# Selective scan on eight cores: even pairs with drives made in turned layout, odd pairs with rows by DMA

## What was changed

Pairs alternate. For an even ("turned") pair, delta times u is transposed once per direction by TensorE; ScalarE scales it by B, block by block, with B as the per-partition scale (the first pair is shared with VectorE); TensorE transposes the result back into PSUM, where the scan reads it as the drive. Its decay lies in SBUF, and its C product is made by GpSimd. For an odd pair GpSimd makes the drives, the decay lies in PSUM (the same banks), and VectorE makes the C products from P_c. The B rows of odd pairs and the C rows of even pairs are no longer spread by TensorE: B and C are stored to DRAM once per layer and loaded back, one row broadcast over 64 partitions, into three SBUF slots. The result of a scan is multiplied in place. Both layers' entry weights are loaded at the start, and the second layer's prepared products move to the first layer. Many semaphores are merged.

```diff
+        results = prod4[:, 0:2, :], prod4[:, 2:4, :], state
+        spread_decays, kept_decays = (P_m[:], P_b[:]), (drive[:, 0, :], drive[:, 1, :])
...
+                def load_rows(i):                       # SyncE
+                    load, j = t * LOADS + i, i - 1 if i % 2 else i + 1
...
+                    if load >= 3:
+                        sp.wait_ge(*used(load - 3))
+                    for q, rows in enumerate((lower, upper)):
+                        row = bc_store[t, kk // 2, 2 * NS * (i % 2) + NS * (kk % 2) + q * MS + m, :]
+                        sp.dma_start(slots[load % 3][rows], row.unsqueeze(0).broadcast_to([DH, L])).then_inc(
+                            slot_in[load % 3].sem, 16)
...
+                def drives(j):                          # GpSimd
...
+                    pool.wait_ge(*landed(load))
+                    for dh in range(2):
...
+                        if pair >= 2:
+                            pool.wait_ge(scanned.sem, n - 3)
+                        nc.gpsimd.tensor_tensor(drives_of[dh], (du_high if dh else du_low)[:, kk % 2, :],
+                                                slots[load % 3], ALU.mult).then_inc(drive_out.sem, 1)
+
+                def times_c(j):
...
+                    pool.wait_ge(*landed(load))
+                    for dh in range(2):
+                        pool.wait_ge(scanned.sem, 2 * pair + dh + 1)
+                        last = nc.gpsimd.tensor_tensor(place(pair, dh), place(pair, dh), slots[load % 3], ALU.mult)
+                    last.then_inc(pool_multiplied.sem, 1)
+
+                drives(1)
+                for j in TURNED:
+                    kk, m = divmod(j, MS)
+                    if m == MS // 2 and kk + 1 < KD:
                         delta_u(kk + 1)
+                    times_c(j)
+                    if j + 3 < PAIRS:
+                        drives(j + 3)
...
+                def scale_du(pair, blocks):             # ScalarE
...
+                    for b in blocks:
+                        for q in range(2):
+                            n = b * 2 * NS + NS * (kk % 2) + q * MS + m
+                            last = nc.scalar.activation(
+                                turned_part(b, q), du_block(b),
+                                ACT.Identity, scale=b_turned[:, kk // 2, n:n + 1])
+                    last.then_inc(scaled.sem, 1)
...
+                for j in TURNED:
...
+                    def next_drive():
+                        if m == MS - 2:
+                            act.wait_ge(du_mm.sem, du_mm.at(t, kk + 3))
+                            nc.scalar.copy(du_turned, image(P_c[:])).then_inc(du_act.sem, 1)
+                            act.wait_ge(du_act.sem, du_act.at(t, kk + 2))
+                        act.wait_ge(drive_turned.sem, nth_unit(2 * (first + j) + 1))
+                        scale_du(first + j + 2, range(TB))
+
+                    if j and j + 2 < PAIRS:
+                        next_drive()
...
+                    decay_of(j + 1, 0)
...
+                    decay_of(j + 1, 1)
...
+                    if j + 2 < PAIRS:
+                        decay_of(j + 2, 0)
+                        decay_of(j + 2, 1)
...
+                    if j == 2:
+                        softplus_rest()
+                        take_b(1)
...
-                for n in range(first, end):             # VectorE
-                    kk, i = divmod(n - first, 2 * MS)
-                    scan(slice(None, None, -1) if ORDER[kk] >= 2 else slice(None), n)
-                    if n > first:
-                        times_c(n - 1)
...
+                    decay, drive = (kept, spread) if pair % 2 == 0 else (spread, drives_of[dh])
...
+                for j in TURNED:
+                    back = slice(None, None, -1) if ORDER[j // MS] >= 2 else slice(None)
+                    for dh in range(2):
+                        scan(back, first + j, dh)
...
+                    for dh in range(2):
+                        scan(back, first + j + 1, dh)
+                    times_c(first + j + 1, 0).then_inc(multiplied.sem, 1)
+                    if j + 2 < PAIRS:
+                        times_c(first + j + 1, 1).then_inc(multiplied.sem, 1)
...
+                def turn_drive(pair, dh):               # TensorE
+                    for b in range(TB):
+                        last = nc.tensor.transpose((P_m, P_b)[dh][:, b * 128:b * 128 + 128],
+                                                   turned_drive[:, dh, b * 128:b * 128 + 128], sw("ident"))
+                    last.then_inc(drive_turned.sem, 1)
...
+                for j in TURNED:
+                    pair, (kk, m) = first + j, divmod(j, MS)
+                    if j + 2 < PAIRS:
+                        pe.wait_ge(scaled.sem, nth_pair(pair + 2))
+                        for dh in range(2):
+                            pe.wait_ge(scanned.sem, 2 * pair + dh + 3)
+                            turn_drive(pair + 2, dh)
...
+                    pe.wait_ge(pool_multiplied.sem, nth_pair(pair))
+                    add_up(pair, 0)
+                    add_up(pair, 1)
+                    keep_pace(j)
...
+                    pe.wait_ge(multiplied.sem, nth_unit(2 * pair + 3))
+                    add_up(pair + 1, 0)
+                    add_up(pair + 1, 1)
+                    keep_pace(j + 1)
+                    if m == MS // 2 and kk + 1 < KD:
+                        pe.wait_ge(du_pool.sem, du_pool.at(t, kk + 1))
+                        turn_du(kk + 1, P_c, range(TB))
+                        pe.wait_ge(du_act.sem, du_act.at(t, kk + 2))
...
+                    spread_c(pair + 3)
```

More of the change, by code:

```diff
@@ L49, with nth_unit, nth_pair @@
 BLOCKS = (1, 3, 2, 0)
+LOADS = PAIRS
+TURNED = tuple(range(0, PAIRS, 2))
+def nth_unit(n):
+    pair, dh = divmod(n, 2)
+    t, j = divmod(pair, PAIRS)
+    return t * PAIRS + j // 2 * 2 + dh + 1
+def nth_pair(pair):
+    t, j = divmod(pair, PAIRS)
+    return t * (PAIRS // 2) + j // 2 + 1
 def columns(spec):
@@ L117, in program @@
         pick_bc = sb("pick_bc", [128, 2 * MS, 128], F32R)
+        bc_rows = sb("bc_rows", [128, L])
+        bc_store = nc.dram_tensor("bc_store", (LAYERS, 2, 4 * NS, L), F32, kind="Internal").ap()
+        b_turned = sb("b_turned", [128, 2, TB * 2 * NS])
         def lw(layer, name, a=0, n=None):
             at, rows, cols, row0 = (ENTRY if name in ENTRY else LAYER)[name]
-            table = EW if name in ENTRY else LW[layer]
+            table = (EW if name in ENTRY else LW)[layer]
             return table[row0:row0 + rows, at + a:at + (cols if n is None else a + n)]
@@ L162, in program @@
         nrm, sq, rs = nrm_buf[:], drive[:, 0, :], drive[:, 1, :]
[L163 removed]
+        drives_of = fourth[:, 1, :], nrm_buf[:]
         next_sq, next_rs = b_all[:, 0, :], b_all[:, 1, :]
@@ L211, in program, with place, turned_part, du_block @@
         tap_banks = [P[:, part] for part in halves for P in (P_b, P_c)]
-        states = state[:, 0, :], state[:, 1, :], fourth[:, 0, :]
-        decays = P_m[:], fourth[:, 3, :]
+        results = prod4[:, 0:2, :], prod4[:, 2:4, :], state
+        spread_decays, kept_decays = (P_m[:], P_b[:]), (drive[:, 0, :], drive[:, 1, :])
         quarters = [slice(h * HALF // 2, (h + 1) * HALF // 2) for h in range(2)]
         eighths = [slice(h * MINE // 2, (h + 1) * MINE // 2) for h in range(2)]
+        def place(pair, dh):
+            return results[2 if pair % 2 else pair // 2 % 2][:, dh, :]
+        def turned_part(b, q):
+            at = b * 128 + q * DH
+            return turned_drive[:, :, at:at + DH].rearrange("p h (r c) -> p h r c", c=HW)
+        def du_block(b):
+            rows = 128 // HW
+            return du_turned[:, b * rows:(b + 1) * rows].rearrange("p (h r) c -> p h r c", h=2)
         def image(ap):
@@ L269, in program, with landed, used @@
         delta_out = flag("delta_out", KD + 1)
[L270 to L282, removed]
+        du_dve, du_pool = flag("du_dve", 2), flag("du_pool", KD - 1)
+        b_mm, b_out = flag("b_mm", 2), flag("b_out", 2)
+        du_mm, du_act, du_half = flag("du_mm", KD + 1), flag("du_act", KD), flag("du_half")
+        scaled, scaled_half, drive_turned = flag("scaled", PAIRS // 2), flag("scaled_half"), flag("drive_turned", PAIRS)
+        c_mm, slot_in = flag("c_mm", PAIRS // 2), [flag(f"slot_in_{i}") for i in range(3)]
+        pool_multiplied = flag("pool_multiplied", PAIRS // 2)
+        exp_out, scanned, summed = (flag(n, UNITS) for n in ("exp_out", "scanned", "summed"))
+        multiplied, drive_out = flag("multiplied", PAIRS), flag("drive_out", PAIRS)
+        def landed(load):
+            return slot_in[load % 3].sem, 32 * (load // 3 + 1)
+        def used(load):
+            t, i = divmod(load, LOADS)
+            pair = t * PAIRS + (i - 1 if i % 2 else i + 1)
+            return (pool_multiplied.sem, nth_pair(pair)) if i % 2 else (drive_out.sem, nth_unit(2 * pair + 1))
         y_out = flag("y_out", 3)
@@ L302, in program @@
```

(181 more changed lines are left out.)

430 lines of the change are left out of this document (195 added, 235 removed).

## The computation

```python
# x: (4, 64, 32, 32); two blocks of this kind, then five smaller layers
def step(h, inp):                      # over L = 1024 positions
    ut, dt, bt, ct = inp               # K = 4 directions, Di = 128, N = 16 states
    dA = jnp.exp(dt[..., None] * A)
    h = dA * h + dt[..., None] * bt[:, :, None, :] * ut[..., None]
    y = jnp.sum(h * ct[:, :, None, :], axis=-1)
    return (h, y)
...
delta = jax.nn.softplus(dts + dt_proj_b[None, :, :, None])
A = -jnp.exp(A_log).reshape(K, D_INNER, D_STATE)
out_y = _selective_scan(xs, delta, A, Bs, Cs, Ds.reshape(K, D_INNER))
...
# then: span convolution, softmax attention, top-2 experts, additive attention, top-6 lattice
```

## Where the time went without the edit

| what | value |
|---|---|
| time, median of 3 runs | 796.72 us (795.83 to 797.17) |
| the profiled execution, its own time | 795.5 us |
| its span, slowest core (all cores) | 793.5 us (788.3 to 793.5) |
| busy VectorE | 638.2 us (80%) |
| busy TensorE, matmuls | 598.4 us (75%) |
| busy GpSimd | 434.1 us (55%) |
| busy ScalarE | 416.1 us (52%) |
| bytes moved by DMA | 21.29 MB |

### Profiler output for the unedited kernel

The page is one execution under the profiler, slowest core; times in us unless marked ns, Lnnn a source line. Parts: engine busy times, 40 slices in busy tenths (PEclk is TensorE's granted clock), DMA queues, the critical chain, the costliest instruction groups (busy, mean ns, idle before and its releaser), DMA issues. The chain is left out here.

```text
span 793.5 us, 6498 instructions; the slowest of 8 cores (788.3 to 793.5 us)
## 1 busy us (share of the span) xinstructions
PE 598.4 (75%) x2311; PEld 254.0 (32%) x2311; DVE 638.2 (80%) x619; ACT 416.1 (52%) x451; POOL 434.1 (55%) x163
## 2 busy tenths in 40 slices
PE   5886657666586898666855765677898989889897
PEld 2342112112122333321211221222467854323454
DVE  0689999999999757999999999996345264598745
ACT  3657444454454266665434445442125564599952
POOL 0237999869999411779997699993104210000000
PEclk9787999789979699789799899998697989999999
DMA  9341210211000003031021020000000000000000
GB/s 270 104 118 27 53 26 1 53 26 39 15 0 1 0 0 80 0 76 31 0 53 26 1 53 0 1 0 0 1 0 1 1 2 0 1 1 1 1 1 7
DMA packets 5215, 21.29 MB, mean 27 GB/s; under 512 B 928, under 2 KB 1312, under 8 KB 4928
## 3 DMA queue, kind: packets, MB, share of 16 engines
q1 hardware_dynamic: 5184, 20.89, 10.4%
HBM read 8.17 MB, written 0.13 MB: 10 GB/s over the span
## 5 line engine op out<-in xcount | busy, mean ns | idle before, releaser
L1159 PE MATMUL P_y<-prod,shared_weights 128*64 128x512 f32 x544 | 172.1, 724 | 74.1 <-DVE prod L873 74.0
L426 POOL TENSOR_TENSOR spare<-soft,spare 128x1024 f32<-128x1024 f32 x60 | 184.6, 3097 | 22.9 <-ACT spare L573 22.9
L583 ACT ACTIVATE P_m<-lqhk,A_neg 128x1024 f32<-128x1024 f32 x64 | 71.6, 1119 | 110.2 <-DVE state L863 71.9
L426 POOL TENSOR_TENSOR nrm<-soft,spare 128x1024 f32<-128x1024 f32 x32 | 117.4, 3668 | 0.0
L1159 PE MATMUL P_c<-parts,pick_bc 64*128 64x512 f32 x128 | 51.3, 483 | 73.3 <-DVE prod L873 68.7
L426 POOL TENSOR_TENSOR fourth<-soft,spare 128x1024 f32<-128x1024 f32 x32 | 77.3, 2416 | 50.0 <-ACT spare L573 47.8
L573 ACT COPY spare<-P_b 128x1024 f32<-128x1024 f32 x64 | 64.7, 1011 | 73.9 <-PE P_b L1159 68.1
L873 DVE TENSOR_TENSOR prod<-state,P_c 128x1024 f32<-128x1024 f32 x84 | 99.9, 1189 | 0.1
L583 ACT ACTIVATE fourth<-delta,A_neg 128x1024 f32<-128x1024 f32 x64 | 73.5, 1149 | 28.1 <-DVE state L863 15.1
L1159 PEld LDWEIGHTS P_y<-prod,shared_weights 128*64 128x64 f32 x544 | 31.5, 152 | 168.6 <-DVE prod L873 131.1
L1159 PEld LDWEIGHTS P_c<-parts,pick_bc 64*128 64x128 f32 x128 | 20.9, 204 | 133.0 <-DVE prod L873 127.8
(11 more groups left out here) (328 smaller groups left out, 1051.3 us busy)
## 6 DMA issues: line engine op xcount, KB each, us to landing
soft<-soft SPq DMA_DIRECT2D x24, 256.0 KB, 2.9
lqhk<-delta SPq DMA_DIRECT2D x16, 256.0 KB, 3.7
shared_weights<-in_shared_w SPq DMA_DIRECT2D x1, 3892.0 KB, 22.8
delta<-delta SPq DMA_DIRECT2D x8, 256.0 KB, 4.4
entry_weights<-in_entry_w SPq DMA_DIRECT2D x2, 961.0 KB, 5.7
delta<-in_pick_w SPq DMA_DIRECT2D x1, 1024.0 KB, 11.7
pick<-in_select_w SPq DMA_DIRECT2D x1, 384.0 KB, 13.4
shared_weights<-in_shared_w SPq DMA_DIRECT2D x1, 289.0 KB, 3.7
```

What stands on the lines that cost most here:

```text
L426: nc.gpsimd.tensor_tensor(drives_of[n % 4], (du_high if dh else du_low)[:, kk % 2, :], b_all[:, pair % 2, :], ALU.mult).then_inc(drive_out ...
L583: nc.scalar.activation(decays[dh], step_high[:, kk, :] if dh else step_low[:, kk % 2, :], ACT.Exp, scale=A_neg[:, t, at:at + 1]).then_inc( ...
L1159: return nc.tensor.matmul(out[:, part], lhsT, rhs[:, part], start=start, stop=stop)
```

## Measured

Change in run time: +0.9%.

| | before | after |
|---|---|---|
| median time | 795.67 us (793.25 to 797.17, 6 runs) | 802.88 us (800.12 to 805.16, 6 runs) |
| ratio, 95% interval | | 1.009 (1.0065 to 1.0115) |
| span of the profiled execution | 793.5 us | 801.4 us |

A forecast was written before the change was run, and what follows sets the result against it. A loop through ScalarE, VectorE and TensorE was taken to bind at 12.0 us per two pairs: 16 x 12.0 = 192, plus 10, about 202 us a layer against 225, saving 44 us in both layers: 753 us, range 735 to 778.

The forecast's parts named there:

- VectorE fills the scan stage: Scan stage: VectorE's scans and C products take 13.8 us per two pairs; dropping two C products leaves 11.5 us.
- the slowed scans go: Scan stage: scans of two SBUF operands, up to 4.5 us beside GpSimd, should nearly all vanish with one operand in PSUM.
- Its own sum: VectorE in the scan stage: four scans of 2.27 us and two C products of 1.19 us, 11.5 us per two pairs.
- GpSimd keeps up with four products at 2.36 us: Scan stage: GpSimd's four products per two pairs take 9.4 us undisturbed, so it does not bind.
- A loop through ScalarE, VectorE and TensorE: Scan stage: pieces 4.6, decay 1.12, scans 4.55, transposes 1.04, handovers 0.6 make 11.9 us, taken as 12.0 per two pairs.
- Softplus, the copies of turned delta times u at group changes and the start: Scan stage: these, with softplus's table loads, now stand in the loop and add 10 us a layer.
- 192 + 10 us: One layer's scan stage: 16 double pairs of 12.0 us plus 10 us of extras, about 202 us against 225 before.
- The strongest way to the slower side: Scan stage: 0.39 us pieces give a 13.5 us loop, TensorE's queue and late rows 14.6; about 812 us; slower: chance 0.09.

## Review

### Why the prediction was wrong

A double pair is one even and one odd pair; a layer has 16. A piece is one of ScalarE's 16 scalings of 128 columns by B.

*VectorE fills the scan stage and gets rid of two of four C products (result times C) per double pair; the slowed scans go.* Right. VectorE's busy time fell from 638.2 to 548.0 us; no scan with a PSUM operand passed 2.29 us, where scans with two SBUF operands had reached 4.5. Its own sum was put at 11.5 us a double pair; with half of ScalarE's pieces left out VectorE ran without a gap at 11.0, as each instruction starts about 0.1 us before the one ahead ends in the rows.

*GpSimd keeps up with four products at 2.36 us.* Right: they took 2.36 us and GpSimd mostly waited for scans.

*A loop through ScalarE, VectorE and TensorE binds at about 12.0 us per double pair, with 16 scaled pieces in 4.6 us.* Right: the pieces took 4.79 us (no row of before showed two of them back to back; the estimate of 0.29 us apart came out), and nine of fifteen double pairs of the first layer took 12.1 us on average. With half of the pieces left out they took 11.0 to 12.2.

*Softplus, the copies of turned delta times u at group changes and the start cost 10 us a layer.* This is the step that failed. Of a group change, where the next direction of the scan begins, it named only the copy. A layer's scan stage, put at 192 + 10 us, took 232 us in the first layer and 230 in the second. Measured on the slowest core, the first layer lost 39 us beyond ordinary double pairs: 7 at its first two and 32 at four places, where ScalarE idled 8.7 to 10.4 us for TensorE. **The main cause of the slower time is this wait, which makes a double pair about 8 us longer four times a layer.** At three of the four places the next direction's delta times u has to be transposed by TensorE and copied by ScalarE before ScalarE's next pieces, and the odd pair's decay, for which VectorE waits, comes behind those. At the fourth, TensorE has to project the second block of turned B rows. About half of the loss is queue order: this work stood behind the add-ups of two pairs (the matmuls that sum their products) in TensorE's queue. In one place the PSUM bank of the transposes was free at 154.2 us and they began at 158.3. Moving transposes and projection ahead of the add-ups, with nothing removed, took the kernel from 802.9 to 770.9 us. Leaving them out, with their copies, took it to 739.6: the other 31 us are the wait for the bank, transposes and copy themselves, and what they push back, in shares that the runs do not give. Together it is 63 us, more than the 50 us by which 753 was missed. That last kernel kept every row load and every piece, so neither made these places long. Nor does the granted clock explain the 32 us: between 375 and 470 us, on the slowest core, it was 0.82 in the kernel after and 0.78 in the faster one with the order alone changed.

The Trainium skill, page "PSUM — Partial Sum Buffer", section "Engine vs sequencer instructions", says that matmuls start and complete in program order. The trace agrees: between 154.2 and 158.3 us TensorE worked through the add-ups and pace-keeping matmuls that stood ahead.

The size could have been estimated from the kernel before and the diff. Its groups between 100 and 200 us (busy us, mean ns, idle before):

```profile
L1159 PE MATMUL P_y<-prod,shared_weights 128*64 128x512 f32 x114 | 36.1, 718 | 21.0 <-DVE prod L873 20.8
...
L1271 PE MATMUL P_y<-shared_weights,zeros 128*64 128x512 f32 x22 | 13.0, 677 | 0.0
```

TensorE's add-ups were busy 36.1 us for about 14 pairs, 2.5 us a pair, and the matmuls on zeros that keep its pace 0.9 us a pair. Two of each, the transposes (1.04 us) and the copy (about 1.0) stand in a row in the new order: an estimate of 8 to 9 us for each group change, three times a layer, and a like wait for the B block. The 10 us hold no such wait.

*The strongest way to the slower side: pieces of 0.39 us, late row loads and TensorE's longer queue, 812 us.* The time, 802.9 us, came out near it by luck, and for one of its three reasons: 16 pieces took 4.79 us, 0.30 us each, and rows were late once a layer, at the start. TensorE's queue had no number of its own; with the rows it was given 1.1 us in every double pair, while the loss lay in four of 16, at about 8 us each. And the sum is off: 812 leaves out the 10 us a layer that the forecast itself adds; 16 x 14.6 + 10 a layer would have given about 834. (In the forecast's own sum 225 less 202 is 23, not 22, which makes 751.)

### What to carry to other kernels

When an in-order engine gets a rare job that another engine waits for, its price is all that stands between the last free moment and the result, not its own length: here 1.1 us of transposes and a copy of 1.0 made a stretch of 12 us about 8 us longer each time. Walk through such a point engine by engine, at its place in the program, before lumping it as some extra. And a move to the front passes the wait on: the projection that was put ahead of the add-ups made a scan wait 6.4 us for them.

### What the runs showed of the hardware

Behind a long wait TensorE ran slower for a while. Eight transposes that followed an idle time of 7.50 us took 1.94 us, the same eight behind 1.43 us of idle time 1.06 us. The granted clock was 0.50 between 225.4 and 229.5 us (the level of 1.2 GHz) and 1.00 between 237.7 and 241.0 (2.4 GHz). In the timeline of the kernel after:

```profile
225.42 1.94 PE L1391 MATMUL P_m<-shared_weights,fourth 128*128 128x128 f32 x8 [7.50 <-DVE state L1013]
...
237.79 1.06 PE L1391 MATMUL P_m<-shared_weights,fourth 128*128 128x128 f32 x8 [1.43 <-DVE state L1013]
```

The length of the wait ahead does not settle it: in the run with the transposes moved ahead of the add-ups, the eight took 1.07 us behind one wait of 2.35 us and 1.94 behind another of 2.35. Nor does the mean clock follow the waits alone: between 100 and 200 us the slowest core had 0.90 before, 0.83 after, 0.85 with the transposes moved and 0.90 without them; but between 375 and 470 us the kernel with the transposes moved, whose waits were shorter, had 0.78 and the kernel after 0.82.

ScalarE's scaled pieces of 128 columns have a duration of 388 ns each but follow each other every 0.29 us (16 in 4.79). The Trainium skill, page "ScalarE: Activation LUTs", section "Rules for kernel authors", budgets about 0.3 us for an instruction whose bias is a pointer operand (here the scale is one) and 0.83 ns an element; by that an estimate for 128 elements would be 0.41 us. The row's duration is near it. The loop goes by the spacing, which is about 0.1 us shorter than the duration.
